# A decoder layer on one core: the cross attention's slots rebuilt (two pairs' weighted sums in every second slot, projections in the others)

## The chip, the cores and the metric

The kernel runs on one core of a Trainium2 chip. The metric is device time in microseconds for one execution. The core has five engines with in-order queues of their own: TensorE (PE in the profile, its weight loads PEld), VectorE (DVE), ScalarE (ACT), GpSimd (POOL) and SyncE (SP), which here only issues DMAs. Engines wait for each other through semaphores.

## The reference

Input x is 16 batches of 56 tokens by 256 features; each batch has a context of 1500 rows. One decoder layer with post-norm is computed:

```python
x = _layernorm(x + _L0_attn_ref(x, w_qkv, w_out, ...))          # self attention, 16 heads of 16, causal, rotary
x = _layernorm(x + _L0_xattn_ref(x, ctx_2048, wq, bq, wkv, bkv, wp, bp))
x = _layernorm(x + _L0_ffn_ref(x, gate_w, ..., w1, b1, w2, b2)) # 8 experts, the best 2 of each token
# cross attention:
q = _qdq(x) @ _qdq(wq).T + bq                  # _qdq: rounded to an int8 grid per row
k, v = jnp.split(cond @ wkv.T + bkv, 2, axis=-1)
attn = softmax(einsum('bnhd,bmhd->bhnm', q, k) / 4)
out = _qdq(einsum('bhnm,bmhd->bnhd', attn, v)) @ _qdq(wp).T + bp
```

## The kernel before

Two batches make a tile of 128 rows (8 tiles, `TILES`). Nearly three quarters of the time is a long pipeline that runs three things at once, written out by hand for each engine: the cross attention of batch b, the key and value projection of batch b+1 from its context, and the self attention (`a_step`, 15 steps) of the next tile, with the end of the cross attention (`b_step`, 6 steps) of the tile before. The expert stage (from about 840 us) follows and is not touched.

**Slots.** A batch has 8 head pairs (`PAIRS`), and `batch()` gives each pair a slot, so a tile has 16 slots: slots 1 to 8 for its first batch (j = 0) and 9 to 16 for its second (j = 1). In a slot PE does, in this order:

1. `shift_row(p)` (L1231): turns the negated row maxima `nm_row` into a row by two f16 matmuls. ACT copies it into rows 96 and 97 of `qbd` (`row_step`), so that the next scores come out with the maximum taken off. It waits for the maxima and for all three exponentials of the pair before.
2. `scores` (L1221) of the next pair: 3 matmuls of 500 columns. DVE takes their maximum (`max_step`, L412, L415, L417). In slots 8 and 16 these are the scores of pair 0 of the next batch, and they wait for all its keys of the first head half (`k_in[0]`) and for `qbd` from POOL (`qbd_step`, L934).
3. one `a_step`, at the slots of `A_AT` (step 0 in slot 1, where it needs x; 4 in slot 5; 5 in slot 7; 11 in slot 13; 13 in slot 15).
4. `scores_T` (L1246) groups 0 and 1 of pair p, transposed: 4 matmuls each; ACT takes the exponential (`exp_step`, L1055) into `pT`. They have two PSUM banks in turn, so each group waits for the exponential two groups back.
5. a projection unit, then `scores_T` group 2, then `pv(p-1)` (L1266): the weighted sum of the values, 48 small matmuls into four strips of columns of the array; then the `b_step`, and in slots 1, 3, 5 and 7 a second unit.

**Units.** The context comes in 3 chunks of 500 rows, and each chunk gives 4 units: keys of head halves g = 0 and 1 (L1202) and values g = 2 and 3 (L1209). All units share one PSUM bank: a unit waits until the one before is copied out (`unit_out`). A value unit is copied out by ACT alone; a key unit by ACT (L1029) and then by DVE (L406), and DVE does that at its place in its own slot order. `ORDER` gives the units' order, `unit_slots` their slots: a unit in every slot and a second one in slots 1, 3, 5, 7. The last key units are u8 (g = 0, slot 6 or 14) and u10 (g = 1, slot 7 or 15); u11 is a value unit.

**Context.** Each chunk is split into a rounded part (`ctx_hi_step`, DVE L398) and the rest (`ctx_lo_step`, POOL L906), in two places used in turn. POOL's order is fixed by `iteration()`: after the last `ctx_lo_step` of a tile (chunk 0 for the next tile's second batch) come the four `qbd_step`s for the next tile, the first of which is what `scores` of slot 16 waits for.

**SP.** For each key unit SP waits for its copy, sends `k_two` to DRAM (L802), waits until that has landed (`k_out`), and issues three transfers back into `k_st` (L805). Context loads (L796) stand between. `load_x` (L789, L790: `a_x`, `a_xT`) of the next tile stands at the head of SP's loop, so behind the last key unit of the loop's round before; `a_step` 0 in slot 1 waits for it.

## Time and profile before

| | us |
|---|---|
| median of 3 runs | 1086.03 (1078.37 to 1089.54) |
| the profiled execution | 1076.3 |
| its span, first to last instruction | 1074.1 |
| PE busy in the span | 885.8 (82%) |
| DVE, ACT, POOL busy | 603.6, 450.1, 231.6 |
| mean granted TensorE clock | 0.934 |

The span is the time from the first to the last instruction. A busy PE is one with a matmul in flight; back-to-back matmuls overlap, so the distance of two starts tells more than a duration. `[0.42 <-ACT pT L1055]` at a row's end says that the engine was idle for 0.42 us before it and what ended the wait. The granted clock has two levels, 1.00 (2.4 GHz) and 0.50 (1.2 GHz).

### The profile page before, as it was taken

The numbers are of one execution on the slowest core, as the hardware profiler recorded it, in microseconds if no ns is written. First come the engines' busy times: TensorE is split into PE (matmuls) and PEld (weight loads), VectorE is DVE, ScalarE is ACT, GpSimd is POOL, SyncE is SP. The second block draws the span as 40 slices with busy tenths as digits, with TensorE's granted clock in tenths as the row PEclk, the third lists the DMA queues.
The fourth block names the chain that finished last, engine by engine and source line by source line (L and its number), as shares of the span: only waits on it lengthen the run. The fifth ranks groups of instructions, "written<-read, shape, count | busy, mean of one in ns | idle before, by whom it ended". The sixth has DMA issues, their size and how long they took to land.

```text
span 1074.1 us, 29741 instructions
## 1 busy us (share of the span) xinstructions
PE 885.8 (82%) x12205; PEld 714.6 (67%) x12206; DVE 603.6 (56%) x1091; ACT 450.1 (42%) x1042; POOL 231.6 (22%) x198
## 2 busy tenths in 40 slices
PE   6669998897999899989989998999897119999970
PEld 3546876676677577766776776777675018999960
DVE  5547666867675676768667765866764401111105
ACT  2315454544455445545544554555454103322310
POOL 5123022213211321223123112312200240000016
PEclk9869999999999999999999998999999559999995
DMA  7624443434244343334343343434330574545523
GB/s 205 224 65 127 122 135 93 121 92 136 78 126 121 97 123 119 106 120 125 98 141 90 115 121 102 126 115 119 95 90 3 235 279 156 186 158 190 180 87 100
DMA packets 83745, 137.51 MB, mean 128 GB/s; under 512 B 11090, under 2 KB 71954, under 8 KB 79792
## 3 DMA queue, kind: packets, MB, share of 16 engines
q1 hardware_dynamic: 81376, 126.39, 38.1%
q0 software_dynamic: 2256, 9.44, 2.4%
q8 instruction: 92, 1.51, 0.6%
q14 instruction: 21, 0.17, 0.1%
HBM read 102.61 MB, written 33.10 MB: 126 GB/s over the span
## 4 chain that ended last, share of the span: by engine, by line
PE 51%; issue 16%; DVE 11%; DMA 9%; ACT 7%; POOL 4%; SPq 2%; DVEq 0%; POOLq 0%; ACTq 0%
PE ps L1209 10%; PE ps L1477 7%; PE ps L1489 7%; PE ps L1202 6%; PE ps L1221 5%; PE ps L1246 4%; DMA k_dram<-k_two 4%; DMA k_st<-k_dram 3%; ACT k_two L1029 3%; DVE k_two L406 3%; ACT pT L1055 2%; POOL ctx_lo L906 2%; PE ps L1175 2%; PE ps L1266 2%; DVE negmax L412 2%
## 5 line engine op out<-in xcount | busy, mean ns | idle before, releaser
L412 DVE TENSOR_REDUCE negmax<-ps 112x1 f32<-112x1500 f32 x128 | 219.8, 1717 | 78.7 <-PE ps L1221 78.6
L1055 ACT ACTIVATE pT<-ps 125x448 f32<-125x448 f32 x384 | 195.0, 543 | 162.8 <-PE ps L1246 162.6
L906 POOL TENSOR_TENSOR ctx_lo<-ctx_raw,ctx_hi 128x1000 fp32r<-128x1000 f32 x47 | 109.1, 2321 | 230.6 <-DVE ctx_hi L398 229.3
L406 DVE SCALAR_TENSOR_TENSOR k_two<-ps,bk_sb,k_two 128x500 f16<-128x500 f32 x96 | 70.6, 736 | 108.3 <-ACT k_two L1029 108.2
L1246 PEld LDWEIGHTS ps<-qbd,k_st 98*128 98x128 f16 x1536 | 88.7, 100 | 62.5 <-issue 36.6
L1246 PE MATMUL ps<-qbd,k_st 98*128 98x112 f16 x1536 | 121.7, 216 | 9.1 <-issue 4.0
L1221 PE MATMUL ps<-k_st,qbd 96*112 96x500 f16 x384 | 107.9, 390 | 17.6 <-DMA k_st<-k_dram 17.6
L1029 ACT ACTIVATE k_two<-ps,bk_sb 128x500 f16<-128x500 f32 x96 | 65.0, 677 | 116.0 <-PE ps L1202 116.0
L1156 ACT ACTIVATE hT<-ps,b_col 128x128 f32<-128x128 f32 x168 | 47.9, 368 | 140.7 <-PE ps L1477 140.7
L1209 PE MATMUL ps<-wkv_hi,ctx_hi 128*125 128x256 f32 x384 | 86.7, 308 | 23.2 <-DVE k_two L406 22.9
L1266 PE MATMUL ps<-pT,v_sb 125*17 125x56 f32 x6144 | 101.8, 215 | 0.5 <-issue 0.5
L1013 ACT COPY v_sb<-ps 125x512 f32<-125x512 f32 x96 | 56.3, 587 | 88.4 <-PE ps L1209 88.4
L1266 PEld LDWEIGHTS ps<-pT,v_sb 125*17 125x17 f32 x6144 | 81.3, 99 | 12.3 <-issue 1.0
L1477 PEld LDWEIGHTS ps<-xgT,w_sb 128*128 128x128 f32 x672 | 79.8, 197 | 6.4 <-issue 5.9
L1477 PE MATMUL ps<-xgT,w_sb 128*128 128x128 f32 x672 | 81.8, 282 | 1.9 <-DVE xgT L733 1.2
L1209 PE MATMUL ps<-wkv_lo,ctx_hi 128*125 128x256 f32 x384 | 78.8, 287 | 0.0
L1209 PEld LDWEIGHTS ps<-wkv_hi,ctx_hi 128*125 128x125 f32 x384 | 59.5, 192 | 28.9 <-issue 25.9
L1209 PE MATMUL ps<-wkv_hi,ctx_lo 128*125 128x256 f32 x384 | 78.5, 286 | 0.0
L1489 PE MATMUL ps<-w_sb,hT 128*128 x336 | 75.8, 379 | 0.0
L1202 PE MATMUL ps<-ctx_hi,wkv_hi 128*128 128x500 f32 x192 | 68.5, 438 | 6.1 <-DVE k_two L406 5.3
L1489 PEld LDWEIGHTS ps<-w_sb,hT 128*128 128x128 f32 x336 | 62.3, 190 | 7.6
L733 DVE COPY xgT<-ps 128x256 f32<-128x256 f32 x21 | 8.9, 424 | 102.7 <-PE ps L1175 102.7
(197 smaller groups left out, 1269.0 us busy)
## 6 DMA issues: line engine op xcount, KB each, us to landing
k_st<-k_dram SPq DMA_DIRECT2D x288, 125.0 KB, 2.6
w_sb<-w SPq DMA_DIRECT2D x24, 1024.0 KB, 4.8
ctx_raw<-ctx_T SPq DMA_DIRECT2D x48, 500.0 KB, 4.1
k_dram<-k_two SPq DMA_DIRECT2D x96, 250.0 KB, 2.4
w_sb<-w POOLq DMA_DIRECT2D x5, 1024.0 KB, 10.2
xs<-zeros SPq DMA_DIRECT2D x1, 2688.0 KB, 9.1
xg<-xs SPq DMA_DIRECT2D x21, 128.0 KB, 4.5
ys<-y_sb SPq DMA_DIRECT2D x21, 128.0 KB, 1.7
```

The lines of the kernel that those rows point to most:

```text
L406: V.scalar_tensor_tensor(k_two[:, g, 1], ps[:, BANK_KV, 0:MC], bk_sb[:, g:g + 1], k_two[:, g, 0], ALU.add, ALU.subtract).then_inc(unit_out, 1)
L412: V.tensor_reduce(negmax[0:QW], ps[0:QW, BANK_S:BANK_S + CHUNKS, 0:MC], AX.XY, ALU.max, negate=True).then_inc(max_done, 1)
L906: nc.gpsimd.tensor_tensor(ctx_lo[:, k], ctx_raw[:, k], ctx_hi[:, k].bitcast(F32), ALU.subtract).then_inc(ctx_lo_done, 1)
L1029: nc.scalar.activation(k_two[:, g, 0], ps[:, BANK_KV, 0:MC], ACT.Identity, bias=bk_sb[:, g:g + 1]).then_inc(k_hi_done, 1)
L1055: nc.scalar.activation(pT[0:MT, p % 2, TPC * g:TPC * g + TPC], ps[0:MT, BANK_T + n % 2, 0:TPC * QW].rearrange("p (t n) -> p t n", t=TPC), ...
L1202: last = mm(ps[:, BANK_KV, 0:MC], ws[w][:, k, P * g:P * g + P], cs[x][:, place, k, :], start=(i == 0 and k == 0), stop=(i == 2 and k == CH ...
L1209: last = mm(ps[0:MT, BANK_KV, D * m:D * m + D], cs[x][:, place, k, a:a + MT], ws[w][:, k, D:2 * D], start=(i == 0 and k == 0), stop=(i == ...
L1221: last = mm(ps[0:QW, BANK_S + c, 0:MC], qbd[0:KS, j, p].rearrange("p h s -> p (h s)"), k_st[0:KS, j, p, MC * c:MC * c + MC], start=True, s ...
L1246: last = mm(ps[:, BANK_T + n % 2, QW * i:QW * i + QW], k_st[:, j, p, a:a + P], qbd[:, j, p].rearrange("p h s -> p (h s)"), start=True, sto ...
L1266: last = mm(ps[32 * i:32 * i + VW, BANK_O, QW * (p % 4) + S * hp:QW * (p % 4) + S * hp + S], v_sb[0:MT, j, m, 2 * p + hp], pT[0:MT, p % 2, ...
L1477: last = mm(ps[:, H_BANK + 2 * par + i, P * q:P * q + P], w1_sb[:, par, c, P * f:P * f + P], xgT[:, par, c], start=(c == 0), stop=(c == CH ...
L1489: last = mm(ps[:, Y_BANK + par, 0:D], hT[:, par, f], w2_sb[:, bass.ds(e, 1), f].rearrange("p a n -> p (a n)"), start=(f == 0), stop=(f == ...
```

## The change

- **Slots.** Odd slots now hold one unit, then the weighted sums of the two pairs before (`pv` twice); even slots hold two units and no `pv`. In even slots the first unit stands ahead of the `a_step` and of `scores_T`, the second behind `scores_T` 0 and 1. `scores_T` group 2 is the slot's last work on PE, and its exponential is taken in the next slot, behind `row_step`. `pT` has three places instead of two.
- **Units.** A new order: keys of chunk 1 and 2 follow each other (u5, u6), u11 is now a key unit, and `k_two` and `k_dram` have two places for g = 0. Key units are u0, u2, u5, u6, u8, u11. On DVE all the slot's key copies stand at the end of the slot, behind the `b_step`.
- **Context.** `ctx_hi_step` of chunk 1 moves to slot 1, of chunk 0 (for the batch after the next) to slot 7; chunk 2 is at the end of slot 3.
- **Row.** `shift_row` is one f16 transpose of 112 columns, in the bank that the last exponential does not use, and waits for two exponentials of the pair before, not for three.
- **SP.** One call for each key unit; `load_x` stays at the head of the loop.

```diff
-        ORDER = ((0, 2, 1, 3), (0, 1, 2, 3), (0, 2, 1, 3))
+        UNIT = ((0, 0), (0, 2), (0, 1), (0, 3), (1, 2), (1, 0), (2, 0), (1, 3), (1, 1), (2, 2), (2, 3), (2, 1))
+        C_FREE = (9 - UNITS, 0, 4)
         def unit_slots(slot):
-            edges = [0, 2, 3, 5, 6, 8, 9, 11, UNITS]
-            us = list(range(edges[slot - 1], edges[slot]))
-            return us[:1], us[1:]
+            edges = [0, 1, 3, 4, 6, 7, 9, 10, UNITS]
+            return list(range(edges[slot - 1], edges[slot]))
...
             def batch(b, j, t, t_next, units_on, t_before):   # DVE
...
                     if t_next is not None:
                         a_step(ak, t_next)
-                    if ak != 0:
-                        unit_steps(b + 1, 1 - j, early, ctx_on)
+                    if slot == 1 and units_on:
+                        ctx_hi_step(b + 1, 1 - j, 1)
+                    elif slot == 2 and not (isinstance(b, int) and b == 0):
+                        o_step(b - 1, 1 - j, t - 1 + j)
+                    elif slot == 7 and t_next is not None:
+                        ctx_hi_step(b + 2, j, 0)
                     if t_before is not None:
                         b_step(bk, t_before)
                         b_tail(bk, t_before)
-                    unit_steps(b + 1, 1 - j, late, ctx_on)
+                    if units_on:
+                        for u in unit_slots(slot):
+                            unit_step(b + 1, 1 - j, u)
+                        if slot == 3:
+                            ctx_hi_step(b + 1, 1 - j, 2)
...
             with sp.Fori(0, TILES - 1) as it:                 # SP
                 load_x(it + 1)
                 for j in range(2):
-                    for c in range(CHUNKS):
-                        k_chunk(2 * it + 1 + j, 1 - j, c, (2 * it + 2 + j, j))
+                    b, b_next = 2 * it + 1 + j, 2 * it + 2 + j
+                    for u in KEY_UNITS:
+                        keys(b, 1 - j, u)
+                        if u in (0, 5, 8):
+                            load_ctx(b_next, j, (0, 5, 8).index(u))
...
             def batch(b, j, t_next, units_on, t_before):      # ACT
...
                     row_step(b, j, p)
+                    if p > 0:
+                        exp_step(b, p - 1, 2)
+                    elif b > 0:
+                        exp_step(b - 1, PAIRS - 1, 2)
+                    if even:
+                        units(b + 1, 1 - j, us[:1])
+                    if t_next is not None:
+                        a_step(A_AT_ACT.get(PAIRS * j + slot, -1), t_next)
                     exp_step(b, p, 0)
                     exp_step(b, p, 1)
-                    if t_next is not None:
-                        a_step(A_AT_ACT.get(PAIRS * j + slot, -1), t_next)
-                    units(b + 1, 1 - j, early)
-                    exp_step(b, p, 2)
+                    if not even:
+                        units(b + 1, 1 - j, us)
...
             def shift_row(b, p):                              # PE
                 pe.wait_ge(nm_lo_done, PAIRS * b + p + 1)
                 if not (isinstance(b, int) and b == 0 and p == 0):
-                    pe.wait_ge(exp_done, CHUNKS * (PAIRS * b + p))
-                for hp in range(2):
-                    last = mm(ps[0:KA, BANK_T + hp, TPC * QW:TPC * QW + S], nm_row[0:QW], id_f16[0:QW, S * hp:S * hp + S],
-                              start=True, stop=True)
-                last.then_inc(row_done, 1)
+                    pe.wait_ge(exp_done, CHUNKS * (PAIRS * b + p) - 1)
+                nc.tensor.transpose(ps[0:KA, BANK_T + CHUNKS * p % 2, TPC * QW:TPC * QW + S].bitcast(F16), nm_row[0:QW],
+                                    id_f16[0:QW]).then_inc(row_done, 1)
...
             def batch(b, j, t_next, units_on, t_before):      # PE
...
                     shift_row(b, p)
                     if slot < PAIRS:
                         scores(b, j, slot)
                     elif units_on:
                         scores(b + 1, 1 - j, 0)
-                    early, late = unit_slots(slot) if units_on else ([], [])
+                    if even:
+                        for u in us[:1]:
+                            unit(b + 1, 1 - j, u)
                     if t_next is not None:
...
                         a_step(A_AT.get(PAIRS * j + slot, -1), t_next)
                     scores_T(b, j, p, 0)
                     scores_T(b, j, p, 1)
...
-                    for u in early:
-                        unit(b + 1, 1 - j, u)
-                    scores_T(b, j, p, 2)
-                    if slot > 1:
-                        pv(b, j, p - 1)
-                    elif later:
-                        pv(b - 1, 1 - j, PAIRS - 1)
+                    if even:
+                        for u in us[1:]:
+                            unit(b + 1, 1 - j, u)
+                    else:
+                        for u in us:
+                            unit(b + 1, 1 - j, u)
+                        for q in (p - 2, p - 1):
+                            if q >= 0:
+                                pv(b, j, q)
+                            elif b > 0:
+                                pv(b - 1, 1 - j, PAIRS + q)
                     if t_before is not None:
                         b_step(B_SLOTS.get(PAIRS * j + slot, -1), t_before, t_next is not None)
-                    for u in late:
-                        unit(b + 1, 1 - j, u)
+                    scores_T(b, j, p, 2)
```

Two places show how the rows move. The first is PE around the end of a tile: before, from the key unit u10 that closes slot 15 (L1202), over slot 16 (L1231 row, L1221 scores, L1175 `a_step` 14, L1246 `scores_T`, L1209 the value unit u11, L1266 `pv`), to `a_step` 0 (L1286) in slot 1.

```order
L1202 MATMUL ps<-ctx_lo,wkv_hi 128x500 x2
L1231 MATMUL ps<-id_f,nm_row 98x56 x2
L1221 MATMUL ps<-k_st,qbd 112x500 x3
L1175 MATMUL ps<-id,a_s 96x128 x4
L1246 MATMUL ps<-qbd,k_st 128x112 x8
L1209 MATMUL ps<-wkv_hi,ctx_hi 125x256 x2
...
L1209 MATMUL ps<-wkv_hi,ctx_lo 125x256 x2
L1246 MATMUL ps<-qbd,k_st 128x112 x4
L1266 MATMUL ps<-pT,v_sb 17x56 x24
L1231 MATMUL ps<-id_f,nm_row 98x56 x2
L1221 MATMUL ps<-k_st,qbd 112x500 x3
L1286 MATMUL ps<-wqkv_sb,a_xT 128x512 x2
```

The same place of the changed kernel (26 lines of code further down: L1258 row, L1249 scores, L1233 value unit u10, L1199, L1272 `scores_T`, L1226 the key unit u11, L1312 `a_step` 0):

```order
L1258 MATMUL ps<-id_f,nm_row 98x112
L1249 MATMUL ps<-k_st,qbd 112x500 x3
L1233 MATMUL ps<-wkv_hi,ctx_hi 125x256 x2
...
L1199 MATMUL ps<-id,a_s 96x128 x4
L1272 MATMUL ps<-qbd,k_st 128x112 x8
L1226 MATMUL ps<-ctx_hi,wkv_hi 128x500 x2
L1226 MATMUL ps<-ctx_hi,wkv_lo 128x500 x2
L1226 MATMUL ps<-ctx_lo,wkv_hi 128x500 x2
L1272 MATMUL ps<-qbd,k_st 128x112 x4
L1258 MATMUL ps<-id_f,nm_row 98x112
L1249 MATMUL ps<-k_st,qbd 112x500 x3
L1312 MATMUL ps<-wqkv_sb,a_xT 128x512 x2
```

The tile's last key unit stood a whole slot ahead of `a_step` 0; now it stands a `scores_T` group, a row and the scores ahead of it.

The second is DVE in slots 15 and 16: before, the maximum (L412 to L417), `a_step` 13 (L515), the copy of u10 (L406), the maximum of slot 16, `a_step` 14.

```order
L412 TENSOR_REDUCE negmax<-ps 112x1
L415 TENSOR_SCALAR nm_row<-negmax 112x1
L417 SCALAR_TENSOR_TENSOR nm_row<-negmax,nm_row 112x1
L515 TENSOR_TENSOR q_st<-ps,q_st 32x512
L406 SCALAR_TENSOR_TENSOR k_two<-ps,bk_sb,k_two 128x500
L412 TENSOR_REDUCE negmax<-ps 112x1
```

And in the changed kernel (12 lines of code further down):

```order
L424 TENSOR_REDUCE negmax<-ps 112x1
L427 TENSOR_SCALAR nm_row<-negmax 112x1
L429 SCALAR_TENSOR_TENSOR nm_row<-negmax,nm_row 112x1
L527 TENSOR_TENSOR q_st<-ps,q_st 32x512
L409 CAST ctx_hi<-ctx_raw 128x1000
L424 TENSOR_REDUCE negmax<-ps 112x1
```

A `ctx_hi` cast (L409) now stands right behind `a_step` 13, on which both POOL's `ctx_lo_step` and its first `qbd_step` hang; before, that cast closed slot 13.

## Rows read from the trace of the kernel before

**Rows 1.** The page: the line of busy times, share of the span, instructions.
```profile
PE 885.8 (82%) x12205; PEld 714.6 (67%) x12206; DVE 603.6 (56%) x1091; ACT 450.1 (42%) x1042; POOL 231.6 (22%) x198
```
**Rows 2.** Windows: start:end, length, busy per engine, granted clock, DMA share, GB/s.
```profile
69.07:756.24 687.17, 619.89 (x9655) 488.66 (x9656) 473.78 (x787) 344.66 (x752) 162.22 (x109) 0.98 0.39 113
756.24:824.29 68.05, 57.68 (x1157) 45.11 (x1157) 44.86 (x74) 36.13 (x79) 7.77 (x6) 1.00 0.22 63
```
**Rows 3.** Who PE waited for, 69.07 to 756.24: us in total, times, longest.
```profile
PE ps L1231 <- ACT pT L1055: 18.2, 48, 0.7
PE ps L1221 <- DMA k_st<-k_dram: 17.1, 14, 3.2
PE ps L1209 <- DVE k_two L406: 12.5, 14, 1.6
PE ps L1286 <- DMA a_xT<-x_T: 9.0, 3, 3.3
PE ps L1202 <- DVE k_two L406: 4.5, 6, 0.7
```
**Rows 4.** Timeline: start us, us, engine, line, count [idle before]; PE, tile 3.
```profile
409.28 0.78 PE L1266 MATMUL ps<-pT,v_sb 125*17 125x56 f32 x48
409.99 0.72 PE L1202 MATMUL ps<-ctx_hi,wkv_hi 128*128 128x500 f32 x2
...
450.64 0.37 PE L1246 MATMUL ps<-qbd,k_st 98*128 98x112 f16 x4
450.94 0.79 PE L1266 MATMUL ps<-pT,v_sb 125*17 125x56 f32 x48
452.15 0.24 PE L1231 MATMUL ps<-id_f,nm_row 112*98 112x56 f16 x2 [0.42 <-ACT pT L1055]
```
**Rows 5.** Timeline: DVE in slots 5 and 7.
```profile
397.89 0.68 DVE L450 TENSOR_TENSOR a_s<-ps,causal_sb 128x512 f32<-128x512 f32 x1
...
399.87 1.23 DVE L456 TENSOR_TENSOR a_s<-a_s,a_mx 128x1024 f32<-128x1024 f32 x1
...
406.06 0.48 DVE L530 SCALAR_TENSOR_TENSOR b_y<-ps,b_s,swp_b 128x256 f32<-128x256 f32 x1
...
408.17 0.15 DVE L567 TENSOR_SCALAR b_ve<-b_mv 128x1 f32<-128x1 f32 x1
```
**Rows 6.** Timeline: DVE and POOL in slots 14 and 15.
```profile
447.98 0.68 DVE L398 CAST ctx_hi<-ctx_raw 128x1000 fp32r<-128x1000 f32 x1 [2.45 <-PE ps L1209]
448.74 2.34 POOL L906 TENSOR_TENSOR ctx_lo<-ctx_raw,ctx_hi 128x1000 fp32r<-128x1000 f32 x1 [9.50 <-DVE ctx_hi L398]
455.23 0.69 DVE L515 TENSOR_TENSOR q_st<-ps,q_st 32x512 f16<-32x512 f32 x1
456.09 0.93 POOL L934 TENSOR_TENSOR qbd<-q_st,pmask 96x448 f16<-96x448 f16 x1 [5.02 <-DVE q_st L515]
```
**Rows 7.** Timeline: ACT, DVE, SP behind key unit u10, slot 16.
```profile
457.69 0.23 PE L1231 MATMUL ps<-id_f,nm_row 112*98 112x56 f16 x2
457.95 0.68 ACT L1029 ACTIVATE k_two<-ps,bk_sb 128x500 f16<-128x500 f32 x1 [1.52 <-PE ps L1202]
458.73 0.74 DVE L406 SCALAR_TENSOR_TENSOR k_two<-ps,bk_sb,k_two 128x500 f16<-128x500 f32 x1 [2.80 <-ACT k_two L1029]
459.49 0.34 SPq L802 DMA_DIRECT2D k_dram<-k_two  x1
461.85 1.27 SPq L805 DMA_DIRECT2D k_st<-k_dram  x3
464.19 0.37 SPq L790 DMA_DIRECT2D a_xT<-x_T  x1
```
**Rows 8.** The line of `load_x`'s second transfer, all of the span.
```profile
DMA to landing us min/median/max: 2.0/2.1/4.7
```
**Rows 9.** Timeline of PE and the window behind it: tile 1's `a_step` 0.
```profile
167.05 3.50 PE L1286 MATMUL ps<-wqkv_sb,a_xT 128*128 128x512 f32 x4 [3.20 <-DMA a_xT<-x_T]
166.73:170.15 3.42, 3.10 (x4) 1.33 (x5) 1.10 (x1) 0.00 (x0) 1.08 (x1) 0.50 0.00 0
```

More of the change, by code:

```diff
@@ L246, in decoder_layer @@
         k_out = [sem(f"k_out{g}") for g in range(CH)]
-        k_in = [sem(f"k_in{g}") for g in range(CH)]
+        k_in = [sem(f"k_in{i}") for i in range(CH + 1)]
         qbd_done = sem("qbd_done")
@@ L325, in decoder_layer @@
         f_out = sem("f_out")
[L329 removed]
+        k_dram = nc.dram_tensor("k_dram", (CH + 1, P, 2, MC), F16).ap()
         xs = nc.dram_tensor("xs", (DUMP + 2 * TILES * P, D), F32).ap()
@@ L828, in _ @@
                 for j in range(2):
-                    for c in range(CHUNKS):
-                        k_chunk(2 * it + 1 + j, 1 - j, c, (2 * it + 2 + j, j))
-            for c in range(CHUNKS):
-                k_chunk(B - 1, 1, c, None)
+                    b, b_next = 2 * it + 1 + j, 2 * it + 2 + j
[3 more added lines that the diff above has]
+                            load_ctx(b_next, j, (0, 5, 8).index(u))
+            for u in KEY_UNITS:
+                keys(B - 1, 1, u)
             sp.wait_ge(o_done, B)
@@ L1104, in batch @@
                 for slot in range(1, PAIRS + 1):
-                    p = slot - 1
-                    early, late = unit_slots(slot) if units_on else ([], [])
+                    p, even = slot - 1, slot % 2 == 0
+                    us = unit_slots(slot) if units_on else []
                     row_step(b, j, p)
+                    if p > 0:
[6 more added lines that the diff above has]
+                        a_step(A_AT_ACT.get(PAIRS * j + slot, -1), t_next)
                     exp_step(b, p, 0)
                     exp_step(b, p, 1)
-                    if t_next is not None:
-                        a_step(A_AT_ACT.get(PAIRS * j + slot, -1), t_next)
-                    units(b + 1, 1 - j, early)
-                    exp_step(b, p, 2)
-                    if slot == 1 and not (isinstance(b, int) and b == 0):
+                    if not even:
+                        units(b + 1, 1 - j, us)
+                    if slot == 1 and b > 0:
                         oT_step(b - 1, 1)
@@ L1119, in batch @@
                         b_step(B_SLOTS.get(PAIRS * j + slot, -1), t_before)
-                    units(b + 1, 1 - j, late)
+                    if even:
+                        units(b + 1, 1 - j, us[1:])
             act.wait_ge(kv_in, 16 * len(FOR_KV))
@@ L1389, in batch @@
             def batch(b, j, t_next, units_on, t_before):
-                later = not (isinstance(b, int) and b == 0)
                 for slot in range(1, PAIRS + 1):
-                    p = slot - 1
+                    p, even = slot - 1, slot % 2 == 0
+                    us = unit_slots(slot) if units_on else []
                     shift_row(b, p)
@@ L1397, in batch @@
                         scores(b + 1, 1 - j, 0)
-                    early, late = unit_slots(slot) if units_on else ([], [])
+                    if even:
+                        for u in us[:1]:
+                            unit(b + 1, 1 - j, u)
                     if t_next is not None:
@@ L1441, in _ @@
             batch(B - 1, 1, None, False, TILES - 2)
-            pv(B - 1, 1, PAIRS - 1)
+            for p in (PAIRS - 2, PAIRS - 1):
+                pv(B - 1, 1, p)
             o_back(B - 1, 1)
```

107 lines of the change are left out of this document (58 added, 49 removed).

## The prediction

> **What bounds the kernel now.** I read the page first: PE is busy 82% of the span, the next engine 56% [rows 1]. Then windows by stage. The seven tiles from the first `shift_row` (69.07) to the first one of tile 7 (756.24) take 687.17 us, with PE busy 619.89 of them at a granted clock of 0.98 [rows 2]; that is where the change acts. The last tile takes 68.05 us, and in its second half there is no projection. The expert stage is untouched. A tile takes 687.17 / 7 = 98.2 us on average. So PE sets the pace, and what can be gained is what PE waits for, plus what it spends on switching.
>
> Third, PE's waits in those 687 us [rows 3]. They are of two kinds. Inside the slots it waits for the last exponential before it can make the next row (18.2 us, 48 times) and for DVE's copy of a key unit (12.5 + 4.5 us): 35.2 us, or 5.0 a tile. Once a tile it waits for a chain of DMAs: for keys (17.1 us) or for x (9.0 us), 26.1 us together. These long waits cost more than their length: behind tile 1's wait of 3.20 us the granted clock is 0.50 for 3.42 us [rows 9], so 3.42 us of work at 1.2 GHz stand where 1.7 would do at 2.4 GHz. With about one such stretch a tile I put that at 10 us over the seven tiles.
>
> **What the change takes away.**
> - *Pairs of weighted sums.* The four `scores_T` start at 450.64, `pv` at 450.94; at 0.05 us a matmul of 112 columns 0.11 us of that is the step into `pv`. From `pv` to the next work 0.71 us pass (409.28 to 409.99) [rows 4], of which its own 48 matmuls are some 0.58, my estimate from the same rows; the way out costs 0.13. So 0.24 us for each in-and-out, and there are 4 fewer a batch, 8 a tile: 1.9 us a tile.
> - *Row.* One 112-column transpose for two 56-column matmuls and two weight loads: at most 0.04 us, sixteen times, 0.5 us a tile. It is not in the trace; the bounds are 0 and that.
> - *The wait for the last exponential.* From `pv` at 450.94 to the row at 452.15 there are 1.21 us [rows 4] against 0.71 unhindered, so 0.5 rather than the 0.42 that the row prints. 48 times 0.5 is 24 us, 3.4 a tile. It goes: `scores_T` 2 and the row now stand together and the row waits for two exponentials only.
> - *Waits for DVE's key copy*: 17.0 us, 2.4 a tile, as these places are dissolved. Others appear.
>
> Sum: 8.2 us a tile. On top, the DMA waits of slots 8 and 16 and the old one for x: 26.1 us, and their 10 us of slow clock. The last g = 0 key unit is now u6 in slot 5 or 13, three slots ahead of the scores that need it, instead of u8 with less than two.
>
> **What it adds inside the slots.** DVE copies key units at the slot's end, PE's next unit stands early in the even slot.
> - Slot 5 holds key unit u6. DVE does before it the mask, maximum and subtraction of `a_step` 4, which ran from 397.89 to 401.10, 3.2 us [rows 5]. I lay it out from the slot's row: maxima until 3.6, `a_step` until 6.9, copy until 7.6, while PE reaches u7 at 6.2. 1.5 us.
> - Slot 6 holds key unit u8. Before its copy DVE now does the chain of `b_step` 2, 406.06 to 408.32, 2.3 us [rows 5], that starts only when PE has made `b_step` 2 behind u8. PE reaches u9 about 2.2 us after u8, the copy is there after 3.8: 1.6 us.
> - Slot 12 to 13: the six operations of `a_step` 10 come late, since DVE starts slot 12 with a backlog, and PE wants their result ahead of `scores_T` in slot 13: 2.0 us.
> - Even slots: the second unit waits for ACT's copy of the value unit before it, about 0.9 us, with `scores_T` 0 and 1 (0.4) and an `a_step` between. Where there is none the cover is short: 1.4 us a tile.
> - Odd slots: ACT copies the key unit (0.68) before the row, and only then takes the third exponential, on which `scores_T` 1 waits: 0.9 us a tile, little because mostly an `a_step` covers it.
>
> Sum 7.4 us a tile. Taken with the 8.2 the tiles gain 0.8 each; a layout of all 16 slots gave me nearly 3. I take 2: -14 us for seven tiles, -1.5 for the last.
>
> **What it adds at the end of a tile.** Two steps are moved past a queue.
> - *`qbd` behind `ctx_lo`.* DVE's `a_step` 13 ends at 455.92, and POOL starts `qbd` 0.17 later, 0.93 long [rows 6]; PE's scores of slot 16 stand at 457.7 and are not held up by it. Now `ctx_hi` (0.68) follows `a_step` 13 on DVE, and POOL, in its fixed order, must do `ctx_lo` (2.34 [rows 6]) first. That puts `qbd` 0.7 + 0.1 + 2.3 = 3.1 us later. From the row of slot 15 (452.15): `a_step` 13 ends 3.8 later today and about 4.4 then, since DVE first has the key copy of slot 14 to do; `qbd` is ready at 4.4 + 3.1 + 0.1 + 0.9 + 0.1 = 8.6. PE comes to the scores at 4.8, because slot 15 has no key unit any more (5.5 [rows 4, 7] less about 1.5 for the unit, plus 0.7 for a second `pv` and a little). Stall 3.8 us in each of tiles 0 to 6: +26 us. Queued behind it is all of slot 16, and so the next item.
> - *x behind the last key unit.* Today u10 ends with slot 15; ACT and DVE have copied it at 459.47, `k_dram` is issued at 459.49 and landed at 461.85, three `k_st` go out in 1.27 us, `load_x` follows and is issued whole at 464.19 [rows 7], landing 2.1 later [rows 8] at 466.3: 6.8 us after 459.49. In tile 1 the same chain came 3.20 us late [rows 9]. PE uses slot 16 as cover, 5.5 us and more. Now the last key unit is u11, with only 0.2 us of `scores_T` between it and the row of slot 1. Its copy is done 1.8 us after its end, 1.5 after that row (457.69 to 459.47 is the same way [rows 7]); x lands 6.8 or more later, at 8.3 to 9; PE wants it at 0.75. Stall 7.8 us. It is taken in tiles 1 to 6: +47 us. Nothing on PE's queue can pass it; ACT and DVE run dry.
> - *Clock.* After stalls of 3.8 and 7.8 us I charge 1.5 and 2 us of slow clock, by [rows 9]: 7 x 1.5 + 6 x 2 = +22 us.
>
> **Sum**: -14 - 1.5 - 26 - 10 + 26 + 47 + 22 = +43.5. Against the profiled execution of 1076.3 that gives 1120. The runs' median lies 9.7 above that execution, so beside the median it would be 1130; I forecast between them, **1125**.
>
> A rule of the Trainium skill speaks against one more place. POOL's `ctx_lo` now overlaps DVE's small operations of slots 7 and 8. By its page "SBUF — State Buffer", section "Who interferes with whom", a DVE instruction with two SBUF inputs and a GpSimd one that reads SBUF hold each other off for their whole length. By that rule the second of `max_step`'s small operations could be held there by up to the 2.34 us of L906, and the sum would be up to some 10 us higher; by the rows above there is slack ahead of the next row, and I charge nothing.
>
> **The rivals.**
> - *Main case, both stalls as above: 0.65*, 1100 to 1150.
> - *Faster: 0.06.* The x chain is hidden after all. It decides at the distance from u11's end to `a_step` 0: if x landed within 1 us of the row, which would need a chain 7 us shorter, the sum would be -14 - 1.5 - 26 - 10 + 26 + 10 = -15, and without the `qbd` stall too, -51: 1025 to 1061. Against it stands that the chain takes 6.8 us in [rows 7] and was too late in tile 1 even with a slot as cover [rows 9].
> - *No change: 0.10.* The waits that I put into the slots (7.4 us a tile) do not come, since in a stall DVE and ACT catch up: -45, and the clock costs half: -11, so about -12: 1065 to 1095.
> - *Slower still: 0.14.* The stalls of slots 16 and 1 lie some 5 us apart, the clock stays at 0.50 over the work between and after, as in the 3.42 us of [rows 9] but twice a tile, and the slots' waits come to 10 a tile: +15 and +18: 1150 to 1165.
> - *The grouping does nothing: 0.05.* If the 0.24 us is paid for each pair and not for each switch, 13 us of gain go: 1138.
>
> **How the numbers follow.** The likeliest gives 1125. Leaving out the faster case and half of each neighbour, the range is 1092 to 1155. About 1% is what a measurement of this kernel can tell from no change (1075 to 1097). Faster by more than 1%: 0.07; within: 0.11; slower: 0.82.
>
> **What would show it.** Right: in the new profile PE waits about 7 to 8 us for `a_xT` once a tile, six times, as its largest wait, and 3 to 4 us for `qbd` from POOL, seven times; POOL shows `ctx_lo` directly ahead of `qbd`; the waits of the row for `pT` are gone; a tile takes about 104 us; the granted clock of the seven tiles is below 0.98. Wrong: if `a_step` 0 follows the scores of slot 1 without a gap, or the first `qbd` stands ahead of `ctx_lo`. If the stalls are there and the time is not, the slots gained more than I gave them.

## The result, and the profile after

| | before | after |
|---|---|---|
| median of 4 runs each, us | 1083.88 (1078.37 to 1089.54) | 1100.59 (1097.88 to 1105.24) |
| ratio, 95% interval | | 1.0158 (1.0092 to 1.0224) |
| profiled execution, us | 1076.30 | 1097.88 |
| seven tiles, first row to first row of tile 7 | 687.17 [rows 2] | 713.50 |
| last tile | 68.05 [rows 2] | 66.54 |

The changed kernel is slower, by 16.7 us at the median and 21.6 in the profiled executions. Line numbers of after: row L1258, `scores` L1249, `scores_T` L1272, `pv` L1292, value unit L1226, key unit L1233, `a_step` 0 L1312, key copies L1044 (ACT) and L418 (DVE), `ctx_lo` L920, `qbd` L948.

The page's first line, which answers [rows 1]: TensorE is busy less, though the span is longer.

```profile
PE 873.7 (80%) x12077; PEld 709.3 (65%) x12078; DVE 583.9 (53%) x1091; ACT 460.5 (42%) x1042; POOL 225.6 (21%) x198
```

Windows of the seven tiles and of the last one, with the columns of [rows 2]: TensorE is busy for 9.8 us less, at a granted clock of 0.95 where it was 0.98.

```profile
66.86:780.36 713.50, 610.05 (x9494) 486.68 (x9495) 456.80 (x786) 353.25 (x750) 156.96 (x109) 0.95 0.37 109
780.36:846.90 66.54, 58.08 (x1195) 44.37 (x1192) 43.16 (x75) 37.52 (x80) 7.45 (x6) 1.00 0.24 70
```

Who TensorE waited for in the seven tiles, in total, times and longest, to be read beside [rows 3]. The wait of the row for `pT` was 18.2 us in 48 places and is down to one of 0.2; the two DMA waits of 26.1 us together are gone or of another kind. In their place stand two waits around the end of a tile, one 7 times, the other 6. `issue` in such a row means that the profile shows nothing that TensorE waited for.

```profile
PE ps L1312 <- DMA a_xT<-x_T: 44.6, 6, 7.6
PE ps L1249 <- POOL qbd L948: 23.9, 7, 3.5
PE ps L1233 <- DVE k_two L418: 18.1, 14, 1.4
PE ps L1226 <- ACT v_sb L1027: 4.6, 13, 0.4
PE ps L1292 <- issue: 3.4, 4, 1.1
PE ps L1258 <- ACT pT L1071: 0.2, 1, 0.2
```

The first stall in the timeline of tile 3, slots 15 and 16, the answer to [rows 6] (start, length, engine, line, what, count, idle time before it).

```profile
458.75 0.69 DVE L527 TENSOR_TENSOR q_st<-ps,q_st 32x512 f16<-32x512 f32 x1
459.47 0.68 DVE L409 CAST ctx_hi<-ctx_raw 128x1000 fp32r<-128x1000 f32 x1
...
460.23 2.29 POOL L920 TENSOR_TENSOR ctx_lo<-ctx_raw,ctx_hi 128x1000 fp32r<-128x1000 f32 x1 [16.35 <-DVE ctx_hi L409]
...
462.47 0.93 POOL L948 TENSOR_TENSOR qbd<-q_st,pmask 96x448 f16<-96x448 f16 x1
...
463.66 1.03 PE L1249 MATMUL ps<-k_st,qbd 96*112 96x500 f16 x3 [3.42 <-POOL qbd L948]
```

DVE has made what `qbd` needs at 459.44, and POOL could start it. It stands behind `ctx_lo`, which waits for DVE's `ctx_hi`: `qbd` starts 3.03 us later, and the scores of slot 16 wait 3.42.

The second stall, slot 1 of the next tile, the answer to [rows 7] and [rows 9].

```profile
469.75 0.21 PE L1258 MATMUL ps<-id_f,nm_row 112*98 112x112 f16 x1
469.80 0.68 ACT L1044 ACTIVATE k_two<-ps,bk_sb 128x500 f16<-128x500 f32 x1 [0.41 <-PE ps L1226]
...
470.59 0.74 DVE L418 SCALAR_TENSOR_TENSOR k_two<-ps,bk_sb,k_two 128x500 f16<-128x500 f32 x1 [1.36 <-ACT k_two L1044]
471.35 0.34 SPq L810 DMA_DIRECT2D k_dram<-k_two  x1
473.50 1.27 SPq L813 DMA_DIRECT2D k_st<-k_dram  x3
...
475.85 0.37 SPq L797 DMA_DIRECT2D a_xT<-x_T  x1
478.12 3.49 PE L1312 MATMUL ps<-wqkv_sb,a_xT 128*128 128x512 f32 x4 [7.51 <-DMA a_xT<-x_T]
```

The last key unit is copied out only when the tile is over. From the issue of `k_dram` to the start of `a_step` 0 pass 6.77 us, and nothing further down TensorE's queue may go ahead of it.

And the windows of the work behind each stall, with the second stall itself between them. The last three columns are granted clock, DMA share and GB/s.

```profile
463.66:469.75 6.09, 6.09 (x38) 5.39 (x38) 2.73 (x4) 2.05 (x4) 0.44 (x1) 0.72 0.26 84
...
470.60:478.12 7.52, 0.01 (x2) 0.01 (x1) 2.67 (x4) 0.69 (x2) 1.42 (x2) 0.75 0.40 120
478.12:484.50 6.38, 6.38 (x112) 3.87 (x114) 2.82 (x6) 1.66 (x3) 0.10 (x1) 0.76 0.01 3
```

In the 6.09 us behind the first stall the clock is 0.72, in the 6.38 behind the second 0.76: TensorE idled 3.42 and 7.51 us before, and works partly at 1.2 GHz afterwards. Against full clock the two windows lose 1.7 and 1.5 us.

### The profile page after: what moved, and what is told of

Same layout as the page of the kernel before. It is cut to its first block, busy times and chain, and to the rows that moved or that the text cites. A ratio compares the mean times of both kernels' runs of the same rounds, so it can differ in the third digit from the quotient of the medians.

```text
span 1095.8 us, 29494 instructions
## 1 busy us (share of the span) xinstructions
PE 873.7 (80%) x12077; PEld 709.3 (65%) x12078; DVE 583.9 (53%) x1091; ACT 460.5 (42%) x1042; POOL 225.6 (21%) x198
## 4 chain that ended last, share of the span: by engine, by line
PE 60%; issue 13%; DVE 11%; ACT 7%; DMA 5%; POOL 3%; SPq 1%; DVEq 0%; POOLq 0%; ACTq 0%
PE ps L1233 12%; PE ps L1226 11%; PE ps L1509 7%; PE ps L1521 6%; PE ps L1292 6%; PE ps L1272 4%; PE ps L1249 4%; ACT k_two L1044 2%; PE ps L1301 2%; DVE k_two L418 2%; PE ps L1312 2%; DVE negmax L424 2%; PE ps L1199 2%; DMA k_dram<-k_two 2%; ACT pT L1071 1%
## 5 line engine op out<-in xcount | busy, mean ns | idle before, releaser
L920 POOL TENSOR_TENSOR ctx_lo<-ctx_raw,ctx_hi 128x1000 fp32r<-128x1000 f32 x47 | 109.5, 2331 | 437.1 <-DVE ctx_hi L409 420.4
L1272 PE MATMUL ps<-qbd,k_st 98*128 98x112 f16 x1536 | 128.7, 216 | 10.2 <-ACT pT L1071 3.9
L1272 PEld LDWEIGHTS ps<-qbd,k_st 98*128 98x128 f16 x1536 | 91.2, 100 | 61.8 <-issue 24.5
L1249 PE MATMUL ps<-k_st,qbd 96*112 96x500 f16 x384 | 106.1, 384 | 25.2 <-POOL qbd L948 23.9
L418 DVE SCALAR_TENSOR_TENSOR k_two<-ps,bk_sb,k_two 128x500 f16<-128x500 f32 x96 | 70.9, 738 | 93.0 <-ACT k_two L1044 92.3
L1233 PE MATMUL ps<-wkv_hi,ctx_hi 128*125 128x256 f32 x384 | 93.2, 325 | 23.0 <-DVE k_two L418 23.0
L1044 ACT ACTIVATE k_two<-ps,bk_sb 128x500 f16<-128x500 f32 x96 | 65.0, 677 | 73.3 <-PE ps L1226 70.8
L1292 PE MATMUL ps<-pT,v_sb 125*17 125x56 f32 x6144 | 89.2, 213 | 3.4 <-issue 3.4
L1292 PEld LDWEIGHTS ps<-pT,v_sb 125*17 125x17 f32 x6144 | 78.2, 98 | 18.9 <-issue 14.3
L1233 PEld LDWEIGHTS ps<-wkv_hi,ctx_hi 128*125 128x125 f32 x384 | 64.6, 195 | 35.9 <-issue 30.3
L1233 PE MATMUL ps<-wkv_lo,ctx_hi 128*125 128x256 f32 x384 | 79.7, 290 | 0.0
L1233 PE MATMUL ps<-wkv_hi,ctx_lo 128*125 128x256 f32 x384 | 79.4, 289 | 0.0
L1226 PE MATMUL ps<-ctx_hi,wkv_hi 128*128 128x500 f32 x192 | 69.3, 443 | 11.2 <-ACT v_sb L1027 7.7
L1249 PEld LDWEIGHTS ps<-k_st,qbd 96*112 96x112 f16 x384 | 40.8, 133 | 38.2 <-issue 27.5
```

The source lines that it names most:

```text
L418: V.scalar_tensor_tensor(k_two[:, i, 1], ps[:, BANK_KV, 0:MC], bk_sb[:, g:g + 1], k_two[:, i, 0], ALU.add, ALU.subtract).then_inc(unit_out, 1)
L920: nc.gpsimd.tensor_tensor(ctx_lo[:, k], ctx_raw[:, k], ctx_hi[:, k].bitcast(F32), ALU.subtract).then_inc(ctx_lo_done, 1)
L1044: nc.scalar.activation(k_two[:, i, 0], ps[:, BANK_KV, 0:MC], ACT.Identity, bias=bk_sb[:, g:g + 1]).then_inc(k_hi_done, 1)
L1226: last = mm(ps[:, BANK_KV, 0:MC], ws[w][:, k, P * g:P * g + P], cs[x][:, place, k, :], start=(i == 0 and k == 0), stop=(i == 2 and k == CH ...
L1233: last = mm(ps[0:MT, BANK_KV, D * m:D * m + D], cs[x][:, place, k, a:a + MT], ws[w][:, k, D:2 * D], start=(i == 0 and k == 0), stop=(i == ...
L1249: last = mm(ps[0:QW, BANK_S + c, 0:MC], qbd[0:KS, j, p].rearrange("p h s -> p (h s)"), k_st[0:KS, j, p, MC * c:MC * c + MC], start=True, s ...
```

## The experiments

Theory: the slots themselves became faster, and two waits at the end of the tile, each from a step that was moved past a queue, take more than that. Rivals: the slots did not become faster, or the stalls hide waits that would come anyway. Each ratio is to the kernel before on the same chip; e1, e2, e3 and e6 ran on one chip, the others on a second, so compare ratios across the two. The windows are of the profiled execution.

| kernel | median us | ratio, 95% interval | seven tiles | clock there |
|---|---|---|---|---|
| e1_x_early | 1046.15 | 0.966 (0.960 to 0.972) | 663.07 | 0.97 |
| e2_qbd_first | 1071.82 | 0.990 (0.987 to 0.994) | 687.17 | 0.96 |
| e3_both | 1016.65 | 0.940 (0.935 to 0.946) | 631.03 | 1.00 |
| e6_before_x_early | 1057.20 | 0.977 (0.971 to 0.983) | 668.80 | 0.99 |
| e4_pv_each | 1025.61 | 0.946 (0.942 to 0.950) | 642.17 | 0.99 |
| e5_copies_first | 1013.01 | 0.935 (0.931 to 0.938) | 631.73 | 0.99 |
| e7_row_thrice | 1017.65 | 0.940 (0.936 to 0.944) | 633.07 | 0.99 |
| e8_exp_same_slot | 1120.89 | 1.034 (1.030 to 1.037) | 723.92 | 0.99 |
| e9_copies_first_not3 | 1011.05 | 0.934 (0.931 to 0.937) | 626.41 | 1.00 |
| e10_pv_run_144 | 1047.73 | 0.966 (0.963 to 0.970) | 657.05 | 1.00 |

### One stall at a time: e1, e2, e3

e1: after, with SP's `load_x` taken out from behind the last key unit and put behind u8's transfers, so that x is on its way a few us before it is wanted (in e3's tile 3 its transfer is issued at 421.15 and `a_step` 0 starts at 425.20).

```diff
-            with sp.Fori(0, TILES - 1) as it:
-                load_x(it + 1)
...
+                        if u in (0, 5, 8):
+                            if u == 8 and j == 1 and more:
+                                load_x(it + 2)
                             load_ctx(b_next, j, (0, 5, 8).index(u))
```

> The changed kernel with one edit on SP: the x of the next tile is loaded ahead of the last key unit's transfers (and of the last context load) of the tile, not behind them. Theory: PE's 44.6 us of waiting for a_xT (6 times) go, and with them the 1.8 us of slow clock that slot 1 shows behind each (15.2 us, less 5.9 of work and 7.5 of waiting), 11 us: together -55, so about 1045 us, ratio to before 0.964, and slot 1 takes 5.9 to 6.5 us. Rival A: the long wait is what let DVE and ACT catch up, and the slots are short only because of it; then waits for DVE's key copies and for the row appear in slots 1 to 4 and only 35 to 40 us are won (1060 to 1065). Rival B: the stall costs its length alone and no clock: 1056.

e2: after, with the first `qbd_step` ahead of `ctx_lo` on POOL.

```diff
+                qbd_step(it + 1, 0, 0)
                 ctx_lo_step(2 * it + 3, 1, 0)
-                for j in range(2):
-                    for h in range(2):
-                        qbd_step(it + 1, j, h)
+                for j, h in ((0, 1), (1, 0), (1, 1)):
+                    qbd_step(it + 1, j, h)
```

> The changed kernel with one edit on POOL: the first qbd step of the next tile stands ahead of the ctx_lo step of chunk 0, not behind it. Theory: the 23.9 us in which PE waits for qbd (7 times) go, and the 1.6 us of slow clock behind each, 11 us: -35, so about 1066 us, ratio 0.983; slot 16 takes 4.7 us instead of 9.7. The wait for a_xT stays at 44 to 45 us, since its chain begins at the end of slot 16. Rival A: the two stalls share a cause, and the wait for x grows by what this one loses: same time, 1100. Rival B: ctx_lo now comes 1 us later and holds up the first unit of the next tile: 1075.

e3 is both edits.

> Both edits together (x loaded early on SP, first qbd ahead of ctx_lo on POOL). Theory: the stalls are independent and one behind the other, so the gains add: 1100.6 - 55 - 35 = 1010 us, ratio 0.932, a tile of 89 us in all seven tiles and a granted clock of 1.00 through them. That tests the term that my forecast had too small: a tile of the kernel before takes 93.5 us when its DMA waits are left out, I had booked 2 us a tile for the slots and the trace of the changed kernel shows 4.4. If the slots' gain is their own, a tile takes 89 here. Rival: it is the stalls that let DVE and ACT catch up; without them a tile takes 91.5 and the kernel 1028.

Measured: 54 us less than after for e1 (55 expected), 29 for e2 (35), 84 for e3 (90). First e1's windows and waits in the seven tiles, then e2's.

```profile
66.23:729.30 663.07, 601.25 (x9495) 483.98 (x9496) 455.10 (x786) 353.57 (x750) 157.64 (x109) 0.97 0.39 117
PE ps L1257 <- POOL qbd L956: 24.0, 7, 3.5
```

```profile
67.14:754.31 687.17, 599.44 (x9495) 476.43 (x9496) 456.75 (x786) 352.72 (x750) 160.06 (x109) 0.96 0.38 113
PE ps L1312 <- DMA a_xT<-x_T: 44.7, 6, 7.6
PE ps L1249 <- POOL qbd L948: 4.7, 5, 1.0
```

Each stall stays at its length when the other is taken out, so neither hides the other. The first does not go whole: slot 15 is shorter than before (4.91 us for 5.54), and TensorE still comes 0.9 us ahead of a `qbd` that is now made at once, 5 times in e2 and 6 in e3. Tiles gain 50.4 us in e1, for 44.6 us of waiting; 26.3 in e2, for 19.2; 82.5 in e3, for 62.9 (68.5 less the 5.6 that are left). The rest goes with the clock, which is 0.95 in after, 0.97 and 0.96 with one stall and 1.00 with none; for the same matmuls TensorE is busy 610.1 us in after and 586.8 in e3. The next row is e3's window, then its waits.

```profile
65.69:696.72 631.03, 586.77 (x9495) 470.86 (x9495) 455.20 (x786) 353.00 (x750) 160.29 (x109) 1.00 0.41 123
PE ps L1241 <- DVE k_two L418: 19.3, 18, 1.4
PE ps L1257 <- POOL qbd L956: 5.6, 6, 0.9
PE ps L1300 <- issue: 4.9, 5, 1.5
PE ps L1234 <- ACT v_sb L1035: 4.6, 13, 0.4
PE ps L1266 <- DVE nm_row L429: 2.7, 1, 2.7
PE ps L1280 <- ACT pT L1079: 2.4, 12, 0.2
```

With the stalls away the same slots run a tile in 90.1 us where before had 98.2, and the kernel is 6% faster than before. The theory had 89 us a tile and 1010, the rival (the stalls let DVE and ACT catch up) 91.5 and 1028. Of the 1.1 us that the theory lacks, 0.8 are the waits for `qbd` that are left; the waits for `k_two` and `k_st` and those put down to `issue` rise from 24.3 to 27.4 us in seven tiles, 0.4 us a tile, and that is all that the rows show of the rival.

### The kernel before with x early: e6

The same move of `load_x`, in the kernel before, as an account of what its own DMA wait cost.

> The kernel before with x loaded ahead of the last chunk's key transfers. Theory: its 9.0 us of waiting for a_xT (3 times) go and some 7 us of slow clock behind them, but the waits for keys in slots 8 and 16 stay at 17 us: 1068 us, ratio 0.985. Rival A: the two waits stand in one chain of DMAs, and what x gains the keys lose, since x's transfers now run beside theirs: 1084, ratio 1.00. Rival B: only the 9.0 us: 1075.

```profile
67.80:736.60 668.80, 611.80 (x9654) 485.32 (x9655) 473.64 (x787) 344.94 (x752) 162.53 (x109) 0.99 0.40 117
PE ps L1228 <- DMA k_st<-k_dram: 15.4, 14, 2.5
```

26 us less by the medians, 18.4 in the seven tiles: the 9.0 us of waiting for x [rows 3], 1.7 of the wait for keys, and 7.7 that go with the clock, from 0.98 to 0.99. In the tiles that is what I expected (9 and some 7), by the medians it is more. Rival A falls, since the keys do not lose what x gains. So 2.3% of e3's 6% were to be had in the kernel before by moving one load, with nothing of the change.

### What grouping the weighted sums is worth: e4 and e10

e4 is e3 with `pv(p-1)` in every slot again.

```diff
-                        for q in (p - 2, p - 1):
-                            if q >= 0:
-                                pv(b, j, q)
...
+                    if p >= 1:
+                        pv(b, j, p - 1)
...
```

> Starting point is the kernel e3_both (both stalls taken out, median 1016.65 us, span 1011.3). Here the weighted sums are not grouped any more: one pair in every slot, pv of p-1 behind the last unit, as in the kernel before. Theory (a switch of TensorE into and out of the tiled matmuls of pv costs what the trace of after shows, 0.09 in and 0.14 out, and it is paid for each run of pv, not for each pair): 4 more runs a batch, 16 batches, 64 x 0.23 = 14.7 us more: about 1031, 0.951 of the kernel before (3 us more if the exponentials that pv needs come later). Rival (the grouping does nothing, the cost is paid for each pair): 1016, 0.940. A second rival (in the even slots pv now stands between V unit and next row and covers the key copies, so the waits for k_two, 20.6 us in e3_both, fall by some 8): 1023.

Measured: 9 us more at the median, 11.1 in the tiles, less than expected. What a run costs is seen in the rows; first a single run in e4, then two pairs in one run in e7, whose `pv` is e3's.

```profile
409.81 0.79 PE L1300 MATMUL ps<-pT,v_sb 125*17 125x56 f32 x48
410.52 0.37 PE L1280 MATMUL ps<-qbd,k_st 98*128 98x112 f16 x4
```

```profile
416.54 0.40 PE L1241 MATMUL ps<-wkv_hi,ctx_lo 128*125 128x256 f32 x2
416.87 1.38 PE L1302 MATMUL ps<-pT,v_sb 125*17 125x56 f32 x96
418.18 0.37 PE L1282 MATMUL ps<-qbd,k_st 98*128 98x112 f16 x4
```

48 take 0.71 us from start to start of the next work, 96 take 1.31: 0.60 for 48 more, so 0.11 of way out are saved, besides 0.09 of way in (0.33 from the start of the last two unit matmuls, whose spacing is 0.12). That makes 0.20 a run, 11.2 us for the 56 more in seven tiles. The first rival falls. The second does too, since the waits for `k_two` are 20.3 us in e4 and 19.3 in e3; that its 1023 lies near the measured 1025.6 is luck. What else moved are these two of e4's waits:

```profile
PE ps L1257 <- DMA k_st<-k_dram: 10.1, 6, 2.3
PE ps L1257 <- POOL qbd L956: 1.2, 1, 1.2
```

against 0.9 and 5.6 us in e3, and the `issue` waits (7.2 us in e3) are gone. Most of these holes lie inside the run of 96 short matmuls, as here in e3, where 90 of the 96 are through:

```profile
464.37 1.36 PE L1300 MATMUL ps<-pT,v_sb 125*17 125x56 f32 x90
467.26 0.29 PE L1300 MATMUL ps<-pT,v_sb 125*17 125x56 f32 x6 [1.54 <-issue]
```

They stand in `pv` in every kernel with two pairs in a run, 2 to 6 in its seven tiles, and neither in that of the kernel before nor in e4's. (In the last tile both of these have one, 0.54 and 0.84 us, directly ahead of a run of 48.) Together that is 11.2 - 7.2 + 9.2 - 4.4 = 8.8 of the 11.1. So 11.2 is the price of the runs alone; why e4 waits longer for its keys was not pursued. e10 makes the run longer, with one pair issued again.

```diff
+                        if p >= 2:
+                            pv(b, j, p - 2, False)
                         for q in (p - 2, p - 1):
```

> On top of e3_both: in the odd slots from slot 3 on the weighted sums of pair p-2 are issued once more ahead of the two (48 matmuls more, same values written again), 48 times in all, 42 of them in the seven tiles. By the trace a run of 48 costs 0.57 to 0.58 us start to start, so 48 of them 28 us. The question is the hole: in all kernels that set two pairs of weighted sums together the trace shows single gaps of 0.5 to 1.8 us within the run of 96 short matmuls, put down to 'issue', 4 to 6 per execution (4.9 us in e3_both); in the kernel before and in e4_pv_each, where a run has 48, there is none. Theory (a long run of short matmuls empties what feeds TensorE's queue, so the hole goes with the length of the run): with 144 in a run there are clearly more or longer holes, 12 us and more together, 1016 + 28 + 8 or more: 1052 and up. Rival (the hole belongs to these places of the program, whatever the run's length): 4 to 6 holes as now, 1044 to 1046.

```profile
PE ps L1300 <- issue: 12.4, 15, 1.5
```

Three times as many holes (15 for 5), 2.5 times their time; the tiles are 26.0 us longer than e3's, the medians 31 apart. The time lies between the two expectations, since waits for `k_two` (13.4) and `qbd` (1.0) shrink in exchange; the holes speak for the length of the run. So does their place: in every kernel each hole inside a run stands behind at least 73 matmuls of it, which a run of 48 never reaches. The cause of a hole stays open, since no row shows what feeds TensorE's queue there.

### The row: e7

The transpose is issued three times.

> On top of e3_both: the one f16 transpose that makes the row is issued three times in each of the 128 pairs (the same result is written again). Theory (it costs TensorE some 0.055 us each, start to start, and nothing hides it, since TensorE sets the pace): 2 x 0.055 x 128 = +14 us, 1031, 0.953. Rival (the row stands behind waits that end later anyway, so it is hidden): 1017 to 1019. It prices the row: if theory holds, the change from two matmuls and two weight loads (0.08 start to start) to one is worth 128 x 0.025 = 3 us.

The two more cost what was expected where nothing hides them: three at 413.46, and the scores behind them at 413.61, 0.15 us for three, against 0.05 for one (399.60 to 399.65 in e3).

```profile
413.46 0.31 PE L1267 MATMUL ps<-id_f,nm_row 112*98 112x112 f16 x3
413.61 0.80 PE L1257 MATMUL ps<-k_st,qbd 96*112 96x500 f16 x3
```

The kernel is not slower for it that can be measured (1017.65 for 1016.65; tiles +2.0, where 112 times 0.10 are 11), so the rival holds for the sum: slots with a wait behind the row swallow much of it (waits for `k_two` fall from 19.3 to 16.1, for `qbd` from 5.6 to 3.5, `issue` from 7.2 to 5.6). The row's change of form, 3 us by the expectation's own sum, is then worth less than that; the old form was not run by itself.

### The third exponential: e8

e3 with the third exponential in its own slot again, and a row that waits for all three.

```diff
-                    if p > 0:
-                        exp_step(b, p - 1, 2)
...
+                    exp_step(b, p, 2)
...
-                    pe.wait_ge(exp_done, CHUNKS * (PAIRS * b + p) - 1)
+                    pe.wait_ge(exp_done, CHUNKS * (PAIRS * b + p))
```

> On top of e3_both: the third score group's exponential is taken in the same slot (at its end on ACT, behind its unit copies), and the next row waits for all three exponentials instead of two, as in the kernel before; TensorE's order is unchanged, with the third scores directly ahead of the row. Theory (taking the third exponential out of the row's way is what let the last scores stand next to the row): TensorE now waits between scores_T 2 and the row for the whole exponential of about 0.9 us each time, 112 of 128 times 0.9 = +100 us, about 1120, with a wait of the row for pT of about 100 us. Rival (the other waits of the slot, for key copies and unit copies, come at the same time and shrink in exchange): +30, 1047.

```profile
PE ps L1262 <- ACT pT L1079: 112.0, 112, 1.7
```

104 us more at the median, as the theory said. In exchange the waits for `k_two` (19.3 to 1.9) and for `qbd` (5.6 to none) go, less than the rival wanted. Moving `scores_T` 2 to the slot's end only pays because the row no longer needs its exponential.

### The key copies on DVE: e5 and e9

e5: in every slot the key copies stand ahead of the `b_step`; e9: in every slot but slot 3.

```diff
-                    if t_before is not None:
-                        b_step(bk, t_before)
-                        b_tail(bk, t_before)
                     if units_on:
                         for u in unit_slots(slot):
                             unit_step(b + 1, 1 - j, u)
...
+                    if t_before is not None:
+                        b_step(bk, t_before)
+                        b_tail(bk, t_before)
```

> On top of e3_both: DVE copies the key units of a slot ahead of the b_step and its tail, nothing else changed. Theory (the wait of 1.3 us before u9 in slot 6 or 7 stands there because DVE does a b_step chain of 2.3 us ahead of the copy): at least the wait behind the slot's b_step goes, 1.0 to 1.3 us in each of the 7 tiles: -7 to -9 us, 1008 to 1010, 0.932 to 0.934 of the kernel before; the wait for k_two falls from 20.6 to about 12. Rival (the copy is late anyway, because its PE unit ends late, and the b_step that is now behind it holds up the next slot's maxima): 1016 to 1022, with a new wait of the row for nm_row.

> On top of e3_both: DVE copies key units ahead of b_step and b_tail in every slot but slot 3 of the even batch. In e5_copies_first the wait of 1.33 us for k_two behind slot 6 was gone in six tiles, but two others came: the row of slot 4 left scores_T waiting 1.0 us (slot length 5.24 to 6.42, 1.2 longer), and slot 7 waited 0.95 for b_y. Theory (the 1.2 us in slot 4 come from the key copies of slot 3 standing ahead of the six operations of b_tail 0 there, whose result PE's next b_step wants): without it six or seven tiles gain 1.2 each over e5: -7 to -8 us, 1005 to 1007, 0.928 of the kernel before, and slot 4 is back at 5.24. Rival (slot 4 is late because of something earlier on DVE): same as e5, 1012 to 1014.

First e5's waits that matter, then e9's.

```profile
PE ps L1241 <- DVE k_two L418: 9.4, 14, 1.4
PE ps L1266 <- DVE nm_row L429: 8.7, 7, 2.7
PE ps L1207 <- DVE b_y L542: 5.7, 6, 1.0
```

```profile
PE ps L1245 <- DVE k_two L418: 11.5, 12, 1.4
PE ps L1270 <- DVE nm_row L429: 2.7, 1, 2.7
```

No gain of e5 over e3 is shown, where 7 to 9 us were expected: its median is 3.6 us lower, but the intervals of the two ratios overlap and its tiles are as long (631.73 us for 631.03). The wait for `k_two` falls by 9.9 us and two others rise by 6.0 and 5.7: one is at the row of slot 4, where DVE was busy 5.09 of 5.24 us in e3, the other in slot 7, where it was busy 5.9 to 6.6 of 6.2 to 8.0, and an operation that is put first there makes another late. e9 takes back the one at the row of slot 4 (8.7 to 2.7), as its theory said, and its tiles are 5.3 us shorter than e5's; but its median, 1011.05, misses the expected 1005 to 1007 and can't be told from e5's, so of these 5 us only the one trace speaks. The wait for `b_y` stays (5.7). e9 has the lowest median of all, 6.6% below before. In two tiles it now waits for x again, 1.6 us.

## Why the prediction was right in direction and wrong in size

It said 1125, 1092 to 1155, and it was 1100.6, inside the range but far from its middle, at the lower edge of the main case (1100 to 1150). Of 39 us above the median of before 16.7 came. Slower by more than 1% was right by the median, 1.6%, with an interval from 0.9%. Point by point, in the seven tiles of the profiled execution:

| step | put at | measured |
|---|---|---|
| slots: removed less added | -14 | -29 |
| the DMA waits of before and their clock | -36 | -33 |
| stall at `qbd`, 7 times | 3.8 each, +26 | 3.42 each, 23.9 |
| stall at x, 6 times | 7.8 each, +47 | 7.4 each, 44.6 |
| clock behind both | +22 | +20 |
| last tile | -1.5 | -1.5 |
| start and end of the span | 0 | -3 |

A tile before, free of its DMA waits, takes about 93.5 us (sum of the median slot lengths, with slots 1, 8 and 16 at their unhindered lengths, an estimate; e6's 668.80 less its 15.4 of waits gives 93.3). What the old waits cost is what is left to 687.2. e3's tile takes 90.1, of which 0.8 are the waits for `qbd`, the rest of the first stall. That leaves 89.3 for the slots, 4.2 us less than before, by 7. After less e3 is 82.5 us, 62.9 of them waits, which leaves 20 for the clock; the two windows behind the stalls of tile 3 give 7 x 1.7 + 6 x 1.5 = 21. (With e3's waits for `qbd` booked on the slots it would be 23 and 14.)

**The two chains** were right almost to the tenth. `qbd` ready at 8.6 us from the row of slot 15: the row stands 4.92 before that of slot 16, which starts at 460.02, and `qbd` lets the scores go at 463.66, 8.56 later. TensorE came at 5.1 instead of 4.8, so it waited less. `k_dram` was issued 1.6 us behind the row (put at 1.5), and x was there 6.77 after that (put at 6.8). Both came from laying queue after queue, with durations from rows of before.

**The step that failed** is the sum of the slots: -14 us was put down, -29 came, and the term that was mis-sized is "Sum 7.4 us a tile" under what it adds inside the slots. It measured 3.7 (after's waits in seven tiles: 18.1 us for `k_two`, 4.6 for `v_sb`, 2.6 for `pT`, 0.3 for `a_xq`). With 0.3 a tile for holes it closes: 8.2 - 3.7 - 0.3 = 4.2. "A layout of all 16 slots gave me nearly 3. I take 2": the layout was nearer, and the cut was not argued from any row. It was made because the two sides, 8.2 removed and 7.4 added, gave only 0.8. Slot 5's 1.5 us was 1.31 and slot 6's 1.6 was 1.33, in each of six tiles; but the 2.0 us of slots 12 to 13 (`a_step` 10) did not come: TensorE waited for `a_xq` once, 0.3 us in all. Even slots were put at 1.4 a tile and odd ones at 0.9; the rows show 4.6 us for `v_sb` and 2.4 for `pT` in seven tiles, 1.0 a tile together, and in places a few tenths for `k_two`. The 2.0 us do not come in e3 either, where no stall lets DVE catch up, so the backlog that I laid on DVE at slot 12 was not there. Against that I missed the holes of the long `pv` run: all `issue` waits are 6.0 us in after and 7.2 in e3, and were 4.0 in other places before. Of the removed side e4 puts the pairs at 1.6 a tile (1.9), and e7 the row at less than its 0.5.

**The clock** was charged 22 us and cost about 20, so this term was right. [rows 9] gave 3.42 us at 0.50 for one stall. By its windows after has 3.4 us of it behind the first stall (6.09 us at 0.72) and 6.8 around the second (7.52 at 0.75, 6.38 at 0.76), but of the latter more than half falls into the stall itself, where it costs nothing.

**The median**. The sum gave 1120 against the profiled execution, whose after is 1097.9: 22 off. I then forecast 1125, between this and the sum beside a median of 1086, and that added some of the miss; the median of before moved to 1083.9 with more runs. The 22 us come from these: 15 from the slots, 4.5 from waits, 2 from the clock, 3 from start and end, less 3 from the old waits.

**The rivals.** Neither stall was hidden. "No change" had one right ingredient, slots that wait less than booked, but put 45 us on it where the slots had 15, and its reason, that DVE and ACT catch up in a stall, is worth 3.1 us by e3. "Slower still" had the slots' waits at 10 us a tile, where 3.7 came. "The grouping does nothing" falls by e4. The last sign was the one to read: the stalls are there, the time is not (101.9 us a tile for 104), and the slots gained more.

**The rule of the Trainium skill** (page "SBUF — State Buffer", section "Who interferes with whom") can be seen at work, at little cost. POOL's row of tile 0, and DVE's two small operations beside it:

```profile
86.70 2.32 POOL L920 TENSOR_TENSOR ctx_lo<-ctx_raw,ctx_hi 128x1000 fp32r<-128x1000 f32 x1
```

```profile
87.45 0.16 DVE L427 TENSOR_SCALAR nm_row<-negmax 112x1 f16<-112x1 f32 x1
87.64 1.40 DVE L429 SCALAR_TENSOR_TENSOR nm_row<-negmax,nm_row 112x1 f16<-112x1 f32 x1
```

The first has one input in SBUF and takes 0.16 us under POOL's operation; the second has two and ends at 89.04, when POOL's does (89.02). Its median is 0.16 us. By that rule the trace agrees. In the seven tiles TensorE waited for `nm_row` only once, 2.7 us at the very first row, and there the operation took 0.68, so the hold is 0.5 of it. It is nothing that the change brought: the mean of this operation in the seven tiles is 0.28 us before (L417) and 0.26 after. The sum was rightly made without the rule.

## What to carry to other kernels

When a change moves a step past a queue (a DMA issue behind the last producer, a small operation behind a large one in a fixed order), lay out that queue to the end with durations from the trace: here two such steps cost 82 us in a change whose slots were 23 to 29 us better, and moving them gave a kernel 6% faster than before, 2.3% of it a fault that the kernel before had too. Lay out the slots as carefully, and if a layout and a sum of single items disagree, find the item that is wrong and take no number between. Where an engine is full, as DVE is in slots 4 and 7, another order only moves the wait.
